# Values and gates projected in the middle of layer 1 instead of at the end of layer 0, and logits of the first chunk between the score sums

**Profile.** The page is one execution under the profiler, slowest core; times in us unless marked ns, Lnnn a source line. Parts: engine busy times, 40 slices in busy tenths (PEclk is TensorE's granted clock), DMA queues, the critical chain, the costliest instruction groups (busy, mean ns, idle before and its releaser), DMA issues.

```text
span 506.4 us, 8488 instructions
## 1 busy us (share of the span) xinstructions
PE 423.1 (84%) x2802; PEld 325.3 (64%) x2810; DVE 404.9 (80%) x688; ACT 240.6 (48%) x535; POOL 334.3 (66%) x238
## 2 busy tenths in 40 slices
PE   3958998978645567999999995697979999998875
PEld 2947897966534433555555552472869999998775
DVE  6483777562678539999999995999769899899984
ACT  1155566538563165666666654652552233431700
POOL 5517665535773028999999999300478999998550
PEclk9966999999986699999999999887999999999988
DMA  7812232411111039900000000000000000000042
GB/s 222 265 61 82 83 86 69 69 38 50 50 51 30 0 114 219 246 3 0 0 0 0 0 1 0 2 7 6 1 1 0 2 1 0 0 2 0 12 157 83
DMA packets 26600, 25.48 MB, mean 50 GB/s; under 512 B 3539, under 2 KB 22483, under 8 KB 26182
## 3 DMA queue, kind: packets, MB, share of 16 engines
q1 hardware_dynamic: 24294, 20.39, 14.9%
q0 software_dynamic: 2272, 4.66, 3.7%
HBM read 18.27 MB, written 6.76 MB: 49 GB/s over the span
## 4 chain that ended last, share of the span: by engine, by line
POOL 23%; PE 18%; DVE 14%; issue 8%; ACT 1%; POOLq 0%; DVEq 0%
POOL l_Z L1051 11%; POOL l_Z L1047 9%; PE l_banks L1466 5%; DVE l_banks L1300 3%; PE l_banks L1446 2%; PE l_banks L1449 2%; DVE l_Z L1313 2%; PE l_banks L1447 2%; PE l_banks L1448 2%; DVE prod L1250 1%; PE l_banks L1503 1%; DVE l_banks L1309 1%; POOL prod L1083 1%; PE l_banks L1408 1%; DVE l_ew L1305 1%
## 5 line engine op out<-in xcount | busy, mean ns | idle before, releaser
L1378 PE MATMUL l_banks<-l_Z,l_xs 128*128 128x512 f32 x128 | 63.2, 616 | 7.2 <-POOL l_Z L1051 6.9
L1047 POOL TENSOR_TENSOR l_Z<-l_Z,l_am 128x1024 f32<-128x1024 f32 x32 | 61.2, 1913 | 5.4 <-DVE g_ffn L1223 4.9
L1083 POOL TENSOR_TENSOR prod<-sc,l_v 128x2048 f32<-128x2048 f32 (+15 forms) x16 | 59.8, 3763 | 5.7 <-ACT sc L1197 3.1
L323 POOL DMA_INDIRECT l_xg<-l_x_d,l_source x39 | 38.0, 974 | 37.1 <-PE l_lg L453 17.3
L1051 POOL TENSOR_TENSOR l_Z<-l_Z,l_sr 128x1024 f32<-128x1024 f32 x32 | 61.3, 1917 | 1.5 <-DVE l_sr L1229 1.5
L462 PE MATMUL l_lg<-l_xT,l_wj 128*128 128x128 f32 x312 | 44.6, 288 | 5.0 <-DVE l_fu L767 3.5
L1446 PE MATMUL l_banks<-xhl,ph 128*128 128x256 f32 (+1 forms) x128 | 47.4, 370 | 0.4 <-ACT l_ew L1186 0.4
L1132 ACT ACTIVATE l_Z<-l_Z 128x1024 f32<-128x1024 f32 x32 | 33.9, 1060 | 26.5 <-POOL l_Z L1047 26.5
L462 PEld LDWEIGHTS l_lg<-l_xT,l_wj 128*128 128x128 f32 x312 | 39.3, 198 | 9.4 <-DVE l_wj L773 6.5
L1366 PE MATMUL l_banks<-ph,l_xth 128*128 128x512 f32 x64 | 42.9, 670 | 2.6 <-DVE g_ffn L1223 2.6
L1125 ACT ACTIVATE l_Z<-l_banks 128x1024 f32<-128x1024 f32 x32 | 32.7, 1023 | 21.1 <-PE l_banks L1369 21.1
(11 more groups left out here) (309 smaller groups left out, 1136.4 us busy)
## 6 DMA issues: line engine op xcount, KB each, us to landing
l_y_d<-l_yo SPq DMA_DIRECT2D x39, 64.0 KB, 1.5
x_res<-in_x SPq DMA_DIRECT2D x4, 256.0 KB, 3.5
qkT<-in_gating SPq DMA_DIRECT2D x1, 1024.0 KB, 7.7
qkT<-in_up SPq DMA_DIRECT2D x1, 1024.0 KB, 10.0
l_x_d<-xn SPq DMA_DIRECT2D x4, 256.0 KB, 5.9
prod<-in_phiT SPq DMA_DIRECT2D x1, 1024.0 KB, 4.8
a_v_d<-prod SPq DMA_DIRECT2D x1, 1024.0 KB, 3.9
l_v<-a_v_d SPq DMA_DIRECT2D x8, 128.0 KB, 4.9
```

What stands on the lines that cost most here:

```text
L1047: nc.gpsimd.tensor_tensor(zhalf(v), zhalf(v), over_slots(am, v), ALU.subtract).then_inc(zs, 1)
L1083: nc.gpsimd.tensor_tensor(prod[:, k, :, off:], sc[:, t:t + 1, off:].broadcast_to([P, HD, SEQ - off]), vv[:, :, 0:SEQ - off], ALU.mult).the ...
L1378: last = nc.tensor.matmul(acc_p[:, n, :], xs[:, k, :], Z[:, k, n * BANK:(n + 1) * BANK], start=False, stop=True, skip_group_check=True)
```

**Starting point.**

| | value |
|---|---|
| median of three runs | 511.03 us (510.5 to 511.24) |
| profiled execution, its own time | 508.2 us |
| its span | 506.4 us |
| TensorE matmul busy | 423.1 us (84%) |
| TensorE weight load busy | 325.3 us (64%) |
| VectorE busy | 404.9 us (80%) |
| ScalarE busy | 240.6 us (48%) |
| GpSimd busy | 334.3 us (66%) |
| mean granted TensorE clock | 0.937 of full speed |

**Task.**

```python
qkv = x @ w_qkv + b_qkv
q, k, v = jnp.split(qkv, 3, axis=-1)
...
for off in OFFSETS:
    ...
    scores.append(jnp.einsum('bhnd,bhnd->bhn', q, ks_) * scale)
...
attn = jax.nn.softmax(scores, axis=-1)
...
    out = out + attn[..., i:i + 1] * vs
gate = jax.nn.sigmoid(x @ w_gate + b_gate)
return gathered * gate @ w_out + b_out

logits = (jnp.einsum('tzd,ed->tze', x, phi_w) + phi_b).reshape(t, z, n, p)
D = jax.nn.softmax(logits, axis=3)
C = jax.nn.softmax(logits, axis=2)
X_tilde = jnp.einsum('tznp,tzd->npd', D, x)
...
X_tilde = jnp.tanh(X_tilde)
Y_tilde = jnp.einsum('npd,ndH->npH', X_tilde, expert_w) + expert_b[:, None, :]
Y = jnp.einsum('tznp,npH->tzH', C, Y_tilde)
```

**Modification.**

- The layer 0 block projects only q and k (two PSUM banks each, alternating by group), and the v and gate evictions go from ScalarE and VectorE there. ScalarE's `silu_of(3)` stands ahead of `take_q(1)` and `take_xh(2)`.
- The v projections are made in the layer 1 block after the third score sum, and ScalarE evicts them straight into `vv`, which is stored to DRAM and read back in its new layout. GpSimd waits for it at its first value product; the waits of VectorE and GpSimd ahead of the score products go.
- The gate projections are made after each of the score sums 6 to 9, and ScalarE evicts them.
- The eight parts of the logits of chunk 0, and their exponentials, stood after all score sums; six of them now come one by one after the score sums 10 to 15, the last two after the sums.

```diff
-                        sp.wait_ge(qv_out, 2 * GROUPS)
-                        sp.dma_start(v_d.rearrange("h d b n -> (h d) (b n)"), vT).then_inc(stored_v, 16)
                         sp.wait_ge(phib_back, 64)
...
                             pe.wait_ge(xl_ready, n + 1)
-                            for j in range(4):
-                                if n > 0:
-                                    pe.wait_ge(qv_out if j % 2 == 0 else kg_out, 2 * n - 1 + j // 2)
-                                nc.tensor.matmul(pj(j), wh1[:, j, :], xh[:, sl], start=True, stop=False)
-                                nc.tensor.matmul(pj(j), wh1[:, j, :], xl[:, sl], start=False, stop=False)
-                                nc.tensor.matmul(pj(j), wl1[:, j, :], xh[:, sl], start=False, stop=True).then_inc(qkv_ready, 1)
+                            for j in range(2):
+                                if n > 1:
+                                    pe.wait_ge(q_taken if j == 0 else k_taken, n - 1)
+                                bank = pj(2 * (n % 2) + j)
+                                nc.tensor.matmul(bank, wh1[:, j, :], xh[:, sl], start=True, stop=False)
+                                nc.tensor.matmul(bank, wh1[:, j, :], xl[:, sl], start=False, stop=False)
+                                nc.tensor.matmul(bank, wl1[:, j, :], xh[:, sl], start=False, stop=True).then_inc(qk_ready, 1)
...
-                        take_v(0)
                         scale_first(3)
+                        silu_of(3)
                         take_q(1)
                         take_xh(2)
-                        silu_of(3)
-                        take_v(1)
                         take_q(2)
                         take_xh(3)
-                        take_v(2)
                         take_q(3)
-                        take_v(3)
 
...
-                        take_g(0)
                         norm1_of(2)
                         mix(3)
                         residual(3)
                         stats1_of(3)
                         take_k(1)
                         take_xl(2)
-                        take_g(1)
                         norm1_of(3)
                         take_k(2)
                         take_xl(3)
-                        take_g(2)
                         take_k(3)
-                        take_g(3)
...
                     def _(sp):
-                        sp.wait_ge(stored_v, 16)
-                        for b in range(BATCH):
-                            sp.dma_start(vv[b * HEADS:(b + 1) * HEADS, :, :], v_d[:, :, b, :]).then_inc(v_back, 16)
                         sp.dma_start(ew[:, :, :], a["expert_w"].rearrange("n d h -> d n h")).then_inc(ew_loaded, 16)
                         for g in range(XPT):
                             sp.dma_start(Y[g * SLOTS:(g + 1) * SLOTS, :, :],
                                          a["expert_b"].rearrange("(j g) h -> g j h", g=XPT)[g:g + 1].broadcast_to([SLOTS, NPT, HOUT])).then_inc(eb_loaded, 16)
 
+                        sp.wait_ge(v_taken, GROUPS)
+                        sp.dma_start(v_d.rearrange("h d b n -> (h d) (b n)"), vv[:, :, :].rearrange("p d n -> p (d n)")).then_inc(stored_v, 16)
+                        sp.wait_ge(stored_v, 16)
+                        for b in range(BATCH):
+                            sp.dma_start(vv[b * HEADS:(b + 1) * HEADS, :, :], v_d[:, :, b, :]).then_inc(v_back, 16)
                         sp.wait_ge(y_prod, 4)
...
-                        pool.wait_ge(v_back, 16 * BATCH)
                         nc.gpsimd.tensor_tensor(ring[0], q, kk, ALU.mult).then_inc(pool_prod, 1)
...
+                            pool.wait_ge(v_back, 16 * BATCH) if t == 0 else None
                             pool.wait_ge(sc_ready, 1 if t < ROWS_OF[0].stop else 2)
...
+                        def take_projected(i):
+                            j, n = divmod(i, GROUPS)
+                            act.wait_ge(vg_ready, i + 1)
+                            dst, bias = ((vv[:, :, :].rearrange("p d n -> p (d n)"), COL["b1v"]), (gate[:, :], COL["bgate"]))[j]
+                            nc.scalar.activation(dst[:, n * BANK:(n + 1) * BANK], acc_p[:, i & 1, :], ACT.Identity,
+                                                 bias=cols[:, bias:bias + 1]).then_inc(v_taken if j == 0 else g_taken, 1)
...
                         take_sums(2)
+                        for i in range(GROUPS):
+                            take_projected(i)
                         act.wait_ge(rstd2_ready, 1)
                         for j in range(NPT):
...
-                        take_sums(NO - 4)
-
-                        act.wait_ge(y_prod, 4)
...
-                        exp_b(0, 0)
+                        for s in range(4, NO):
+                            take_sums(1)
+                            take_projected(GROUPS + s - 6) if 6 <= s < 6 + GROUPS else None
+                            act.wait_ge(y_prod, 4) if s == 10 else None
+                            exp_b(0, 0, (s - 10,)) if s >= 10 else None
+                        exp_b(0, 0, range(NO - 10, 8))
...
-                        dve.wait_ge(v_back, 16 * BATCH)
                         score_product(1)
                         score_product(2)
...
-                        score_sums(0, 4)
+                        def project(i):
+
+                            j, n = divmod(i, GROUPS)
+                            sl = slice(n * BANK, (n + 1) * BANK)
+                            pe.wait_ge(clipped, 4) if i < GROUPS else pe.wait_ge(bT_out, 2)
+                            if i >= 2:
+                                pe.wait_ge(v_taken if i - 2 < GROUPS else g_taken, divmod(i - 2, GROUPS)[1] + 1)
+                            nc.tensor.matmul(acc_p[:, i & 1, :], wh1[:, 2 + j, :], xh[:, sl], start=True, stop=False)
+                            nc.tensor.matmul(acc_p[:, i & 1, :], wh1[:, 2 + j, :], xl[:, sl], start=False, stop=False)
+                            nc.tensor.matmul(acc_p[:, i & 1, :], wl1[:, 2 + j, :], xh[:, sl], start=False, stop=True).then_inc(vg_ready, 1)
+
+                        def logits_b(c, k, parts=range(8)):
...
+                        for i in range(GROUPS):
+                            project(i)
+                        score_sums(3, 4)
                         pe.wait_ge(br_ready, 1)
+                        pe.wait_ge(v_taken, GROUPS)
...
-                        score_sums(6, NO)
-                        pe.wait_ge(y_ready, 4)
...
-
+
+                        for s in range(6, NO):
+                            score_sums(s, s + 1)
+                            project(GROUPS + s - 6) if s < 6 + GROUPS else None
+                            pe.wait_ge(y_ready, 4) if s == 10 else None
+                            logits_b(0, 0, (s - 10,)) if s >= 10 else None
                         def denominators(c, k):
...
-                        pe.sem_inc(yb_out, 2)
-                        pe.sem_inc(yb_ready, 2)
-                        logits_b(0, 0)
+                        logits_b(0, 0, range(NO - 10, 8))
                         logits_b(1, 1)
+                        pe.wait_ge(g_taken, GROUPS)
                         denominators(0, 0)
                         outputs(0, 0)
...
```

More of the change, by code:

```diff
@@ L213, in layer0_block @@
                 y_stored, y_got = [sem(f"y_stored_{n}") for n in range(Y_SLOTS)], [sem(f"y_got_{g}") for g in range(GROUPS)]
-                (scaled, silu1, mixed, x1_ready, var1_ready, rstd1_ready, normed1, x1T_ready, xh_ready, xl_ready, qkv_ready, qv_out, kg_out) = map(sem, (
-                    "scaled", "silu1", "mixed", "x1_ready", "var1_ready", "rstd1_ready", "normed1", "x1T_ready", "xh_ready", "xl_ready", "qkv_ready", "qv_out", "kg_out"))
+                (scaled, silu1, mixed, x1_ready, var1_ready, rstd1_ready, normed1, x1T_ready, xh_ready, xl_ready, qk_ready, q_taken, k_taken) = map(sem, (
+                    "scaled", "silu1", "mixed", "x1_ready", "var1_ready", "rstd1_ready", "normed1", "x1T_ready", "xh_ready", "xl_ready", "qk_ready", "q_taken", "k_taken"))
                 (x_turned, xjT_ready, wj_ready, gu_ready, sg_ready, fu_ready, y_ready, y_out) = map(sem, (
@@ L621, in take_q @@
                         def take_q(n):
[L622 to L627, removed]
+                            act.wait_ge(qk_ready, 2 * n + 1)
+                            nc.scalar.activation(qkT[:, 0, n * BANK:(n + 1) * BANK], pj(2 * (n % 2)), ACT.Identity, bias=bqs[:, 0:1], scale=SCALE1).then_inc(q_taken, 1)
                         attend_out(1)
@@ L872, in take_k @@
                         def take_k(n):
[L873 to L878, removed]
+                            dve.wait_ge(qk_ready, 2 * n + 2)
+                            nc.vector.tensor_scalar(qkT[:, 1, n * BANK:(n + 1) * BANK], pj(2 * (n % 2) + 1), cols[:, COL["b1k"]:COL["b1k"] + 1], None, ALU.add).then_inc(k_taken, 1)
                         attend_max(1)
@@ L981, in layer1_block @@
```

(25 more changed lines are left out.)

**Estimate beforehand.** The prediction took a three-engine chain to pace layer 0's tail, GpSimd to bound the slot passes, and VectorE to be full in the score stage. Terms -6.3, +0.3 and -3.4 us were summed as -9.3 us: 501.7 us, range 498.5 to 505.5.

**After the run.** New time over old: 0.9868, so faster.

The changed kernel takes 503.62 us (median of four runs, 501.46 to 504.79), the kernel before beside it 510.76 us. The ratio is 0.9868 with a 95% interval of 0.9829 to 0.9908: faster by 7.1 us in the medians, inside the predicted range and 2.2 us short of the predicted gain. The profiled execution took 502.54 us, its span is 500.8 us and its mean granted clock 0.953.

What follows compares the result with a forecast made beforehand.

Steps and rivals of the forecast that it cites:

- The forecast had 6.3: Tail of layer 0: the terms -3.6, -1.9 and -0.8 us, together -6.3 us.
- The predicted -3.6 us for the last residual add: Tail of layer 0: with six matmuls and the silu placed ahead, the add comes at about 164.7 instead of 168.3 us.
- The predicted -1.9 us for the six matmuls fewer ahead of the last transposes: Tail of layer 0: the last group's transposes queue behind six matmuls fewer, about 0.32 to 0.43 us apart: -1.9 us.
- -0.8 us for those behind the last xl: End of layer 0: six matmuls fewer and no gate eviction after the last xl, though the clock may be lower: -0.8 us.
- The predicted +0.3 us for the value projections between the slot passes: Slot passes: projections fall into a TensorE hole; four evictions push the tanh back perhaps 1.6 us, net +0.3 us.
- the clock would stay at 2.4 GHz in the score stage: Score stage: gate projections and six eighths of the logits exceed TensorE's slack, but a fuller TensorE should stay at 2.4 GHz.
- The rival, a slow score stage with 520 us: Score stage: clock stays at 1.2 GHz, work needs 38 us instead of 16, about 520 us; slower was given 0.04.
- The predicted -3.4 us for the logits of chunk 0 between the score sums: Score stage: with six eighths interleaved, the logits end at 369.0 instead of 372.4 us, -3.4 us, kept by the balanced chunks.

**Why the prediction was right, and where its sum was off.**

The change was faster mainly because the tail of layer 0 got shorter. From the copy of the low part (`xl`) of token group 1 to the start of the layer 1 block it takes 22.03 us before and 15.37 us after, 6.66 us less, where the medians differ by 7.1 us. In the other profiled executions with this tail it was 15.5 to 16.4 us, so 5.6 to 6.7 us are gained there. The forecast had 6.3. Its sum is also 0.1 us off by itself, as its three parts (-6.3, +0.3, -3.4) make -9.4.

- The predicted -3.6 us for the last residual add, which waited 3.74 us for a silu standing behind an unrelated copy in ScalarE's program: right in what it waits for, and 0.6 us too large. The forecast left out the silu's own 0.63 us, and the add still waits 0.70 us, so 3.04 us of the wait are gone. That the add comes 3.71 us sooner after the xl is made up by something counted elsewhere: the gate eviction of 0.74 us that stood ahead of it on VectorE went too. Moving this one line in the kernel before took the time from 509.19 to 505.78 us (ratio 0.9939, 0.9920 to 0.9958) and this tail from 22.03 to 17.46 us; moving it back in the changed kernel left 505.85 us and a tail of 19.20 us. One move of a line gives about half of the gain.
- The predicted -1.9 us for the six matmuls fewer ahead of the last transposes, and -0.8 us for those behind the last xl: right in sum in the profiled execution, 1.56 and 1.40 us. The second is not steady: from the last xl to the layer 1 block it took 3.5 us in two traces with this tail and 4.8 us in three, where TensorE ran the last projections at a granted clock of 0.50 (1.2 GHz) instead of 1.00, against 4.94 us before. Nor do these gains add to that of the silu. With the silu moved alone the twelve matmuls of group 2 took 2.90 us, 0.23 us apart at a granted clock of 1.00 (2.4 GHz), after TensorE had waited 2.59 us; the six of the changed kernel took 2.42 us, most of them 0.43 us apart at a clock of 0.58, after it had waited 3.18 us, and the transposes behind them 1.05 us instead of 0.60. So the first of these two terms gained almost nothing beyond the silu (4.91 to 4.87 us from the xl of group 2 to the last xl, 4.5 to 5.1 in the other traces). No run isolates what lowered the clock there.
- The predicted +0.3 us for the value projections between the slot passes: right within a few tenths. They ran mostly 0.23 us apart in a hole of TensorE and pushed the tanh back by 1.8 us, where 1.6 were foreseen, and the last score product still came 5.49 us earlier, as the slot passes did.
- That the clock would stay at 2.4 GHz in the score stage: right. The granted clock rose from 0.79 to 1.00 with TensorE busy in all of the 16.00 us. The rival, a slow score stage with 520 us, did not come.
- The predicted -3.4 us for the logits of chunk 0 between the score sums, "which the balanced chunks then keep": TensorE's part came, the keeping failed. TensorE began the denominators, behind all of the logits, at 363.70 instead of 372.24 us, 3.07 us more than the earlier start of layer 1 explains. But the first reciprocal of these denominators gained only 1.78 us, because TensorE now waited 1.01 us for VectorE. GpSimd's half sums, free to start once the score sums and half of the exponentials are done, now started while VectorE was still at the maxima: the last maximum took 2.29 us instead of 0.42 and the subtractions 6.27 us instead of 4.76. With GpSimd held back until the subtractions were done they took 0.43 and 4.76 us, and the reciprocal came 3.06 us earlier than before the change, close to the predicted 3.4. The forecast did not ask what the earlier exponentials would set off on GpSimd.
- Behind the reciprocal more was lost. From it to the end the changed kernel takes 134.75 us instead of 133.09. 1.15 us of it lie up to the outputs of chunk 1: after waits of 1.01 and 3.21 us instead of 3.20 us alone, TensorE's granted clock in ten microseconds from just ahead of the outputs of chunk 0 was 0.69 instead of 0.83, and their 64 matmuls took 10.24 us instead of 9.08. With GpSimd held back the wait of 1.01 us was gone, the clock 0.83 and the 64 matmuls took 9.01 us. The other 0.5 us come later and are not traced to a cause.

In the Trainium skill, the page SBUF — State Buffer, section Who interferes with whom, says that a VectorE instruction with two inputs in SBUF contends with a GpSimd instruction that reads SBUF, that the ports the two engines share are an exclusive lock, and that the order of issue decides which of them blocks. The trace agrees for the maximum: issued 0.37 us after GpSimd's addition of 2.38 us began, it ended 0.28 us after that addition, 2.29 us long instead of 0.42.

What is left of the interleaving is small. With the logits put back behind the score sums, on the same chip, the kernel took 504.35 us against 503.58 us for the changed one, ratios 0.9905 and 0.9877 of the kernel before, and the first reciprocal came 1.79 us later after the slot passes. An earlier measurement of the same kernel on another chip had given 0.9932, so the times alone leave 0.8 to 3.3 us open. The predicted 501.7 us missed the measured 503.62 us by 1.9 us, and the interleaving is the term that fell short: 3.4 us were counted for it, and 1.8 us came up to the first reciprocal. What stays open is the clock in the late outputs: the last 32 output matmuls of the last chunk but one took 4.6 to 4.8 us in the kernel before, in the changed one and with the silu moved in either, but 5.45 to 5.91 us with the logits behind the sums or with the half sums later. That took back most of what these two kernels gained in the outputs of chunk 0; no run isolated its cause.

**What to carry to other kernels.**

Before a change moves work between stages, look for waits whose cause is only the order within one engine's program: one line moved on ScalarE gave 3.4 us by itself, about half of what the whole change gave. When a chain is shortened, list every engine that the earlier result sets free, and what it then runs beside: here GpSimd's additions ran into VectorE's last maximum and subtractions and took 1.28 of the 3.06 us that the earlier logits were worth up to the first reciprocal. A gain that ends in a wait of TensorE can cost again behind it: here the 64 matmuls behind the added wait of 1.01 us ran at a granted clock of 0.69 instead of 0.83 and took 1.2 us longer.

**What the runs showed of the hardware.**

An addition of 2.38 us on GpSimd held a maximum of two operands in SBUF on VectorE until just after its own end: 2.29 us instead of 0.42 us, and 0.43 us when GpSimd was held back. It went the other way too: GpSimd's third addition, which began 1.18 us after VectorE's first subtraction, took 1.86 us, and 0.73 us when the two were kept apart. Behind two waits of TensorE, 1.01 and 3.21 us with 0.70 us of matmuls between them, the granted clock over ten microseconds was 0.69 to 0.71 and 64 matmuls took 10.0 to 10.2 us, in three traces; with the 3.2 us wait alone the clock was 0.83 and they took 9.0 to 9.2 us, in the five others. In the tail of layer 0 the twelve matmuls of the kernel with only the silu moved took 2.90 us at a granted clock of 1.00 and the six of the changed kernel 2.42 us at 0.58, so that half the work saved only 0.5 us.
